# Expert rows scaled and gated where they are made and added to the output by accumulating scatters; attention bodies ordered by query half

**Trace summary.** The page is one execution under the profiler, slowest core; times in us unless marked ns, Lnnn a source line. Parts: engine busy times, 40 slices in busy tenths (PEclk is TensorE's granted clock), DMA queues, the critical chain, the costliest instruction groups (busy, mean ns, idle before and its releaser), DMA issues. The chain is left out here.

```text
span 1545.0 us, 32046 instructions
## 1 busy us (share of the span) xinstructions
PE 1325.1 (86%) x12328; PEld 881.8 (57%) x12328; DVE 1002.2 (65%) x1776; ACT 988.5 (64%) x1143; POOL 629.0 (41%) x657
## 2 busy tenths in 40 slices
PE   5658999999999999998612899999999999999940
PEld 2423333444444443334302788888888888888840
DVE  5856555666666653223467778777777787777838
ACT  2566888777777787996002666666666666666632
POOL 3644555777777762212406122322323223232124
PEclk9889999999999999999555999999999999999985
DMA  3200000000000000001128375665766757667437
GB/s 108 66 4 8 8 8 12 29 29 22 25 29 29 25 22 22 22 28 35 54 63 303 108 250 215 228 246 196 247 223 220 253 194 249 225 214 238 153 125 222
DMA packets 108950, 183.80 MB, mean 119 GB/s; under 512 B 7732, under 2 KB 82484, under 8 KB 108856
## 3 DMA queue, kind: packets, MB, share of 16 engines
q1 hardware_dynamic: 101368, 162.05, 30.6%
q0 software_dynamic: 7488, 20.46, 4.1%
HBM read 159.66 MB, written 22.82 MB: 118 GB/s over the span
## 5 line engine op out<-in xcount | busy, mean ns | idle before, releaser
L382 ACT ACTIVATE EX<-psS 128x1024 f32<-128x1024 f32 x512 | 501.6, 1025 | 122.3 <-PE psS L761 119.0
L1435 PE MATMUL psG<-xh,wh 128*128 128x256 f16 x1248 | 340.9, 273 | 3.7 <-issue 2.3
L1435 PE MATMUL psG<-xh,wl 128*128 128x256 f16 x1248 | 340.9, 273 | 0.0
L1435 PE MATMUL psG<-xl,wh 128*128 128x256 f16 x1248 | 340.8, 273 | 0.0
L789 PE MATMUL psO<-EX,V 128*17 128x256 f32 x4096 | 273.4, 385 | 0.0
L1316 DVE SCALAR_TENSOR_TENSOR wl<-wf,wh 128x2048 f16<-128x2048 f32 x117 | 266.7, 2281 | 0.0
L1108 ACT ACTIVATE wh<-wf 128x2048 f16<-128x2048 f32 x117 | 223.6, 1912 | 0.0
L761 PE MATMUL psS<-QT,KT 64*128 64x512 f16 x1024 | 195.1, 390 | 12.9 <-ACT EX L382 5.9
L1129 ACT ACTIVATE sg<-psG 128x512 f32<-128x512 f32 x156 | 93.1, 597 | 175.2 <-PE psG L1435 175.2
L1170 POOL TENSOR_TENSOR gate<-cnt 128x1 f32<-128x1 f32 x39 | 9.4, 242 | 407.3 <-DVE come L1357 397.5
L1419 PE MATMUL psY<-wh,hh 128*128 128x256 f16 x624 | 170.2, 273 | 3.0 <-issue 3.0
(11 more groups left out here) (195 smaller groups left out, 1900.0 us busy)
## 6 DMA issues: line engine op xcount, KB each, us to landing
wf<-w SPq DMA_DIRECT2D x117, 1024.0 KB, 8.2
wf<-ys_dram SPq DMA_DIRECT2D x16, 512.0 KB, 6.3
xA<-x SPq DMA_DIRECT2D x32, 128.0 KB, 2.1
xC<-x SPq DMA_DIRECT2D x32, 128.0 KB, 2.2
x_dram<-x SPq DMA_DIRECT2D x32, 128.0 KB, 1.7
h_dram<-h SPq DMA_DIRECT2D x32, 128.0 KB, 1.7
X<-x_dram SPq DMA_DIRECT2D x1, 4096.0 KB, 14.6
y<-X SPq DMA_DIRECT2D x8, 512.0 KB, 3.5
```

What stands on the lines that cost most here:

```text
L382: nc.scalar.activation(EX[:, n % EXN, :], psS[n % 2][:].rearrange("p h q -> p (h q)"), ACT.Exp, scale=SCALE).then_inc(b_exp, 1)
L1435: mm = nc.tensor.matmul(psG[p % 2][:, g, n, :], (wh, wl)[a][:, u, n, k * F + f * P:k * F + (f + 1) * P], (xh, xl)[b][:, u, k, :], start=(k ...
```

**Starting point.**

| what | before |
|---|---|
| median of 3 runs (lowest to highest) | 1548.84 us (1547.69 to 1552.03) |
| profiled execution | 1546.79 us, span 1545.0 us |
| granted TensorE clock, mean | 0.93 |
| PE busy | 1325.1 us (86%) |
| VectorE busy (DVE) | 1002.2 us (65%) |
| ScalarE busy (ACT) | 988.5 us (64%) |
| GpSimd busy (POOL) | 629.0 us (41%) |
| DMA traffic | 183.80 MB, mean 119 GB/s |

**Task.**

```python
h = _layernorm(x) * (1 + ca) + sa
x = x + ga * attention(h)              # q and k rotated and normalised, softmax, output projection
h = _layernorm(x) * (1 + cb) + sb
logits = h @ gate_w                    # 8 experts; the two highest are selected, mult[t, 0:2] are their factors
y = einsum('etf,efh->eth', silu(h @ w1[e]) * (h @ w3[e]), w2[e])
x = x + gb * sum_over_the_two_experts(mult * y)
```

**Change tried.** In attention the bodies of a batch now run all four quads of query half 0 and then those of half 1, so that tiles 0 to 3 of a batch are complete after its fourth body; `add` and `norm` follow at a distance of 5 and 6 bodies and no longer 8 and 9. `x1` is stored straight into the output tensor. `h2_dram` rows become twice as wide: their second half holds the token's `gb` row, written by four DRAM-to-DRAM transfers beside the attention bodies.

In the expert stage the factors `mult` (times 1/64, the scale of the weights) are stored to DRAM once; for every block GpSimd gathers 256 of them by an indirect DMA, ScalarE applies them as it moves the rows out of PSUM, GpSimd multiplies by the gathered `gb` half, and an indirect DMA with an add accumulates the rows in the output. Each scatter waits until the one before has landed. Padding rows are dropped by the bounds check. The last combining stage, its 4 MB load of `x1` and the `gbB` load are gone. The loop over blocks is unrolled by 4 in place of 2, since the ring of gathered rows has four buffers.

```diff
+BACK = QUADS + 1
-                self.add = tile(b - TPB)
-                self.norm = tile(b - TPB - 1)
-        ALL = [Body(b) for b in range(BODIES + TPB + 1)]
+                self.add = tile(b - BACK)
+                self.norm = tile(b - BACK - 1)
+        ALL = [Body(b) for b in range(BODIES + BACK + 1)]
...
+                if 1 <= w.b <= B:
+                    sp.dma_start(h2_dram[(w.b - 1) * S:w.b * S, D:2 * D], m6[0, w.b - 1, GB:GB + 1, :].to_broadcast([S, D])).then_inc(gb_st, 16)
...
-                bat, quad, c = b // (2 * QUADS), b // 2 % QUADS, b % 2
+                bat, quad, c = b // (2 * QUADS), b % QUADS, b // QUADS % 2
...
-                    pe.wait_ge(o_at, 2 * QUADS * (c // TPB) + 2 * QUADS - 2 + c % TPB // QUAD + 1)
+                    pe.wait_ge(o_at, 2 * QUADS * (c // TPB) + (c % TPB // QUAD + 1) * QUADS)
...
-            sp.dma_start(X1[:], rows(x1_dram)).then_inc(s_x1, 16)
             blocks(sp, body)
-            sp.wait_ge(s_ys[0], 32 * (BLOCKS // 2 + 1))
-            sp.wait_ge(s_ys[1], 32 * (BLOCKS // 2))
-            for g in range(YB):
-                load(g)
-            for g in range(ENDS):
-                sp.wait_ge(f_x, g + 1)
-                sp.dma_start(out_v[:, g * END:(g + 1) * END, :], X1[:, g * END:(g + 1) * END, :]).then_inc(s_out, 16)
...
                 act.wait_ge(m_y_ps, b + 3)
+                act.wait_ge(s_mr[v], 16 * RC * (b // 2) + 16 * RC)
-                nc.scalar.activation(yr[:, v, :, :], psY[v][:], ACT.Copy, scale=1.0 / WS).then_inc(m_y, 1)
+                for r in range(RC):
+                    ins = nc.scalar.activation(yr[:, v, r, :], psY[v][:, r, :], ACT.Copy, scale=mrow[:, v, r:r + 1])
+                ins.then_inc(m_y, 1)
...
+            def factors(v, b):
+                pool.wait_ge(l_go, b + 1)
+                if reused(b, 2):
+                    pool.wait_ge(m_y, b + 1)
+                pool.wait_ge(gate_mr, b + 1)
+                nc.gpsimd.tensor_tensor(gate[:, 2 + v:3 + v], cnt[:, 0:1], cnt[:, 0:1], ALU.add).then_inc(gate_mr, 1)
+                for r in range(RC):
+                    nc.gpsimd.indirect_dma_start(mrow[:, v, r:r + 1], None, mult_dram,
+                                                 bass.IndirectOffsetOnAxis(ap=go[:, v, 1, r:r + 1], axis=0)).then_inc(s_mr[v], 16)
+            def scatter(ring, b):
+                v = ring % 2
+                pool.wait_ge(m_y, b + 3)
+                nc.gpsimd.tensor_tensor(yr[:, v, :, :], yr[:, v, :, :], xr[:, ring, :, D:2 * D], ALU.mult).then_inc(m_yg, 1)
+                pool.wait_ge(m_yg, b + 1)
+                if reused(b, 1):
+                    pool.wait_ge(s_ys[1 - v], 16 * RC * ((b + v) // 2))
...
+                    nc.gpsimd.indirect_dma_start(out_rows, bass.IndirectOffsetOnAxis(ap=go[:, v, 0, r:r + 1], axis=0),
+                                                 yr[:, v, r, :], None, bounds_check=B * S - 1, oob_is_err=False,
+                                                 compute_op=ALU.add).then_inc(s_ys[v], 16)
...
-            def body(u, i, more):
+            def body(ring, i, more):
+                u = ring % 2
+                if reused(i, 2):
+                    scatter((ring + 2) % RING, i - 2)
                 if ahead(i, 2):
-                    gather(u, i + 2)
-                if reused(i, 2):
-                    scatter(u, i - 2)
+                    gather((ring + 2) % RING, i + 2)
+                if reused(i, 1):
+                    factors(1 - u, i - 1)
...
             def go_list(v, b):
                 if reused(b, 2):
-                    dve.wait_ge(s_ys[v], 32 * (b // 2))
-                nc.vector.tensor_copy(go[:, v, :], lists[:, 1, bass.ds(b * RC, RC)]).then_inc(l_go, 1)
+                    dve.wait_ge(s_ys[v], 16 * RC * (b // 2))
+                    dve.wait_ge(s_mr[v], 16 * RC * (b // 2))
+                nc.vector.tensor_copy(go[:, v, :, :], lists[:, 1:3, bass.ds(b * RC, RC)]).then_inc(l_go, 1)
...
+                    if p == 0 and reused(i, 1):
+                        go_list(1 - u, i - 1)
```

More of the change, by code:

```diff
@@ L48 @@
 ROUND = 1.5 * 2.0 ** 23
-END = 4
-ENDS = NT // END
-YB = 4
+RING = 4
 WS = 64.0
@@ L57, in adaln, with attention @@
     mod_dram = nc.dram_tensor("mod_dram", (B, 6 * D), F32, kind="Internal").ap()
-    x1_dram = nc.dram_tensor("x1_dram", (B * S, D), F32, kind="Internal").ap()
-    h2_dram = nc.dram_tensor("h2_dram", (B * S, D), F32, kind="Internal").ap()
-    ys_dram = nc.dram_tensor("ys_dram", (2 * B * S + BLOCKS * ROWS, D), F32, kind="Internal").ap()
+    h2_dram = nc.dram_tensor("h2_dram", (B * S, 2 * D), F32, kind="Internal").ap()
+    mult_dram = nc.dram_tensor("mult_dram", (2 * B * S, 1), F32, kind="Internal").ap()
+    out_rows = out.rearrange("b s d -> (b s) d")
     with ExitStack() as whole:
         LG = whole.enter_context(nc.sbuf_tensor("LG", [P, NT, E], F32))
-        attention(nc, x, qkv_wT, qkv_b, out_wT, out_b, cT, wmod, gate_w, ident, ident16, rope, mod_dram, x1_dram, h2_dram, LG)
-        experts(nc, w1, w2, w3, ident, below, counts, mod_dram, x1_dram, h2_dram, ys_dram, LG, out)
-def attention(nc, x, qkv_wT, qkv_b, out_wT, out_b, cT, wmod, gate_w, ident, ident16, rope, mod_dram, x1_dram, h2_dram, LG):
+        attention(nc, x, qkv_wT, qkv_b, out_wT, out_b, cT, wmod, gate_w, ident, ident16, rope, mod_dram, out_rows, h2_dram, LG)
+        experts(nc, w1, w2, w3, ident, below, counts, h2_dram, mult_dram, LG, out_rows)
+def attention(nc, x, qkv_wT, qkv_b, out_wT, out_b, cT, wmod, gate_w, ident, ident16, rope, mod_dram, out_rows, h2_dram, LG):
     with ExitStack() as ctx:
@@ L204, in attention @@
         h2_st = [sem(f"h2_st{u}") for u in range(2)]
+        gb_st = sem("gb_st")
         c_h2T_ps = sem("c_h2T_ps")
@@ L324, in _ @@
                 sp.wait_ge(h2_st[u], 16 * NT // 2)
+            sp.wait_ge(gb_st, 16 * B)
         @block.scalar
@@ L643, in body @@
                 if o is not None:
-                    bat, quad = o // (2 * QUADS), o // 2 % QUADS
+                    bat, quad, side = o // (2 * QUADS), o % QUADS, o // QUADS % 2
                     back = psM[1][:].rearrange("p (t h d) -> p t h d", t=QUAD, h=QUAD)
@@ L650, in body @@
                     nc.vector.tensor_tensor(
-                        AT[:, bat % 2, o % 2 * QUAD:(o % 2 + 1) * QUAD, quad * QUAD * HD:(quad + 1) * QUAD * HD].rearrange(
+                        AT[:, bat % 2, side * QUAD:(side + 1) * QUAD, quad * QUAD * HD:(quad + 1) * QUAD * HD].rearrange(
                             "p t (h d) -> p t h d", h=QUAD),
@@ L753, in scores @@
                 b, j = n // UNITS, n % UNITS
-                bat, quad, c, kt, p = b // (2 * QUADS), b // 2 % QUADS, b % 2, j // 2, j % 2
+                bat, quad, c, kt, p = b // (2 * QUADS), b % QUADS, b // QUADS % 2, j // 2, j % 2
                 if b % (2 * QUADS) == 0:
                     pe.wait_ge(t_copy, max(4 * (TPB * bat + 3) + 2, 4 * (TPB * bat + kt) + 1))
-                elif b % (2 * QUADS) in (1, 4) and j == 0:
-                    pe.wait_ge(t_copy, 4 * (TPB * bat + TPB - 1) + (2 if b % (2 * QUADS) == 1 else 4))
+                elif b % (2 * QUADS) in (QUADS // 2, QUADS) and j == 0:
+                    pe.wait_ge(t_copy, 4 * (TPB * bat + TPB - 1) + (3 if b % (2 * QUADS) == QUADS // 2 else 4))
                 for hh in range(2):
@@ L768, in values @@
                 b, kt = g // GROUPS, g % GROUPS
-                bat, quad, c = b // (2 * QUADS), b // 2 % QUADS, b % 2
+                bat, quad = b // (2 * QUADS), b % QUADS
                 t = TPB * bat + kt
@@ L782, in values @@
                         for h in range(QUAD):
-                            mm = nc.tensor.matmul(psO[c][32 * h:32 * h + HV, :], V16[:, bat % 2, i, quad * QUAD + h, v, :],
+                            mm = nc.tensor.matmul(psO[b % 2][32 * h:32 * h + HV, :], V16[:, bat % 2, i, quad * QUAD + h, v, :],
                                                   part[:, (first + h // 2) % 2, h % 2 * HALF:(h % 2 + 1) * HALF],
@@ L788, in values @@
                         for h in range(QUAD):
-                            mm = nc.tensor.matmul(psO[c][32 * h:32 * h + HV, q:q + PIECE], V[:, t % VRING, quad * QUAD + h, :],
+                            mm = nc.tensor.matmul(psO[b % 2][32 * h:32 * h + HV, q:q + PIECE], V[:, t % VRING, quad * QUAD + h, :],
                                                   EX[:, (2 * g + h // 2) % EXN, h % 2 * HALF + q:h % 2 * HALF + q + PIECE],
@@ L932, in experts @@
         NE = [P, NT, E]
-        X1 = sb("X1", [P, NT, D])
-        gbB = sb("gbB", [P, B, D])
         eye = sb("eye", [P, P])
@@ L955, in experts @@
         token = sb("token", [P, 2, LIST, 2, TILES_B], F16)
-        listf = sb("listf", [P, 4, TILES_B])
-        lists = sb("lists", [P, 2, TILES_B + 2 * RC], mybir.dt.uint32)
-        gate = sb("gate", [P, 4])
+        listf = sb("listf", [P, 5, TILES_B])
+        lists = sb("lists", [P, 3, TILES_B + 2 * RC], mybir.dt.uint32)
+        gate = sb("gate", [P, 6])
```

(109 more changed lines are left out.)

15 lines of the change are left out of this document (6 added, 9 removed).

**Estimate beforehand.** The prediction took the expert blocks to be bound by TensorE, busy 100 of 100 us. It summed 1548.8 - 46 - 20 + 6 - 2 + 3 = 1490 us, in 8 of 10 cases between 1477 and 1518 us.

**Outcome.** Slower: a run takes 11.5% more time than it did.

The changed kernel takes 1727.91 us (median of 4, 1723.88 to 1731.97) against 1548.43 us for the kernel before (4 runs): a ratio of 1.1155, 95% interval 1.1138 to 1.1171. The prediction was 1490 us.

The account below looks back on a forecast made before the run.

Parts of the forecast that it names:

- The combining stage: End of kernel: stage goes whole, the end comes about 11 us behind the last matmul, saving 46 us.
- The attention tail: End of attention: loses three of its nine bodies, each 6.7 us, saving 20 us.
- the moved tiles: Attention: three tiles' transposes and projections move into bodies TensorE fills, about 2.2 us each, costing 6 us back.
- Routing without the `gb` load: Start of routing: no longer waits for the gbB load, saving 2 us.
- The lost `x1` load: Before the expert blocks: off the path, since the weights were there before the row lists; no term in the sum.
- The expert blocks: Expert stage: bound by TensorE, additions fall in free time of VectorE and GpSimd; 3 us allowed for first blocks and collisions.
- The rival I named: Expert scatter: accumulating one landing in 13 us costs 74 us, end about 1564 us; only chance given: 0.06 for slower overall.
- collisions of VectorE and GpSimd: Expert blocks: counted with the first blocks in one allowance of 3 us.

**Why the prediction was wrong.**

The main cause: the change closes a loop through GpSimd's instruction order that takes 23.1 us a block where TensorE's work takes 16.15 us. Eviction of block b waits for its gathered factors; that gather is issued behind the scatter and the row gather of the step before; that scatter waits for the eviction of block b - 1. In that round two row gather issues fall beside VectorE's weight residuals (the low float16 parts of the weights) and take 3.05 us in place of 0.96, and a scatter issue 3.04 in place of 1.6. The expert stage grew from 639.6 to 883.3 us, 243.7 us, and the change ended at 1727.9 us, not at 1490.

Taken apart, on the whole kernel: with the factors' gather moved ahead of the scatter it took 1540.7 us; with the factors' gather and its wait removed, and so the factors left out of the output, 1487.9 us; with the loop kept and VectorE's residual operations cut to an eighth 1481.0 us. So neither the loop nor the stretching costs the 244 us by itself: the undisturbed loop fits into a block, and the stretched issues cost TensorE nothing when there is no factor gather. It takes both.

Point by point:

- The combining stage was to give 46 us. It gave 45.0: the span ends 12.0 us behind the start of the last eviction, where it had been 57.0. Right.
- The attention tail was to lose 20 us for three bodies of 6.7 us and give 6 back to the moved tiles. From the last attention output to the last logits it took 55.3 us before and 36.7 after, 18.6 less, so the first part held. With the attention order alone the kernel gained 18.9 us (1550.3 to 1531.4). What the moved tiles cost is not settled: the last attention output came 2.2 us later with the order alone and 8.0 us later in the changed kernel, but 0.1 us earlier in a kernel with the very same attention part. The four `gb` transfers, which the sum left out, may have a share in this.
- Routing without the `gb` load was to save 2 us. From the last logits to the first routing operation it took 6.0 us before and 3.2 after, 2.8 less. The lost `x1` load was said to be off the path: the first transposes came 13.8 us earlier, and 10.6 us at the last logits and 2.8 behind them leave 0.4 us for it and all else.
- The expert blocks were to cost 3 us, for "the multiply, the second issue group and the split eviction fall in that free time". This step failed. VectorE had 24 and GpSimd 71 of 100 us free, and the additions did fit in there by volume: with VectorE's residuals cut, all of GpSimd's additions were there, GpSimd was busy 59.4 us of 100 and TensorE 100. But free time is an average over a block, and what counts is the latency of the chain that must close once in a block. I followed only the scatter's landing into the next wait and not the factors' gather, which is new, stands last in GpSimd's order and is waited for by ScalarE ahead of everything TensorE needs.
- The rival I named, a scatter that lands too late because it adds, was the wrong one. The accumulating scatter landed in 4.3 us, where the plain one of the kernel before took 6.5 us; with a plain scatter, and so a wrong output, the changed kernel still took 1668.0 us, in one run. What the accumulation costs in the main is its issue, 1.6 us against 1.0, twice in each round of the loop.

The stretching could have been read ahead. In the trace of the kernel before, the first row gather issue took 3.04 us beside the residuals and the usual one 0.96, since that kernel's issues fell behind the residuals, beside VectorE operations of 0.69 us. I took "collisions of VectorE and GpSimd" as a few microseconds for all, not as three times the duration of issues that stand in one chain.

The Trainium skill, GPSIMD Engine Reference, Specifications, says that GpSimd's access to SBUF is shared with VectorE and contends with VectorE's instructions that have two SBUF inputs; the residual operation has two. The Trainium skill, DMA: Bandwidth & Descriptors, SWDGE vs HWDGE vs iDMA, adds that descriptors of DMAs issued from GpSimd are written to rings in SBUF. The traces agree: issues of 3.05 us ended 0.9 us behind a 2.27 us operation, and fell to 0.99 us when that was cut to 0.4 us. They also show a case without a cost: in the kernel before, a scatter issue that began with a 0.69 us operation on two SBUF inputs (at 1034.3 us) took 1.01 us.

Left open: what the `gb` transfers and the moved tiles cost in attention, since six profiled kernels with the same attention part reached its last output at 723.1 to 733.9 us. The 53 us between factors first (1540.7 us, runs from 1531.4 to 1544.9) and no factor gather (1487.9 us) are read from the trace as late row gathers: they stand behind a scatter that waits for the eviction, and behind stretched issues. That was not taken apart, and the order of the kernel before, row gather ahead of scatter, was not tried with the change.

**What to carry to other kernels.**

Before adding a gather whose result another engine waits for, walk once round: what its issue stands behind in its own queue, what that waits for, and whether the way comes back to the wait itself; then sum the durations of that round and compare it with the time of one block. Issue what is needed earliest first: here one order of three calls on one engine was worth 187 us. Price GpSimd's issues by what VectorE does beside them at the new place, not by their median at the old one.

**What was not expected of the hardware.**

- An indirect DMA's issue on GpSimd takes 0.96 us alone and 3.05 us when it starts with a 2.27 us VectorE operation on two SBUF inputs (one that started with a 0.69 us operation of that kind took 1.01); VectorE was held up at times too: one residual operation took 3.36 us in the kernel with the factors first.
- An accumulating scatter of 128 rows of 1 KB with a bounds check is issued in 1.6 us, a plain one with the check in 1.0. In the same place the first lands in 4.3 us and the second in 3.0 (medians); neither took over 9 us.
- 128 factors of 4 bytes each took 6.3 us to land in the changed kernel, 5.8 when issued ahead of scatter and row gathers, 3.8 when issued between them, and 2.6 in the changed order with VectorE's residuals cut (medians). So a small gather does not land fast for being small, nor for standing first; what sets these times stays open.
